# Conditioning weights in another order on VectorE, and the MLP weight sums taken later by ScalarE

### What is the reference?

```python
def _weight_quant(w):
    scale = 1.0 / jnp.clip(jnp.mean(jnp.abs(w)), 1e-05)
    return jnp.clip(jnp.round(w * scale), -1, 1) / scale

h = _bitlinear(silu(c), wa0, na0)
h = _hgrn_mlp(h, wa1, na1, wa2, na2)
h = _bitlinear(h, wa3, na3, ba3)
h = _rmsnorm(h, wr, 1e-06)
params = _bitlinear(h, wa4, na4, ba4)        # wa4 is 1536 x 1536
# the layer then uses wi, wf, wg, wo (256 x 256 each) and, last, wm1 (2048 x 256) and wm2 (256 x 1024)
```

### What does the change do?

In the first block one more `wa4` piece is rounded before the wait for the norm, VectorE clips pieces 5 and 11 (were 5 and 8), and it no longer sums `wm1` and `wm2`; only the four small layer weights are totalled there. In the second block ScalarE sums `wm1` as its first instruction and `wm2` in its first step of the third list; TensorE's first step adds them over partitions, and VectorE has two new small steps for mean and reciprocal. GpSimd sets one more constant. The `ORDER` strings have these steps added (one on TensorE, two on VectorE, one on ScalarE).

```diff
-        dve_sums = [("wa4", 1), ("wa4", 5), ("wm1", 0), ("wm2", 0)]
-        dve_pieces = (5, 8)
+        dve_sums = [("wa4", 1), ("wa4", 5)]
+        dve_pieces = (5, 11)
...
-            total_abs([w[0] for w in MAIN_W], 5)
+            total_abs(EARLY_W, 5)
...
-            round_to_magic("wa4", slice(4, 5))
+            round_to_magic("wa4", slice(4, 6))
             v.wait_ge(r_c, 5)
             seq.did(v.tensor_tensor(h[:, 0:12, :], h[:, 0:12, :], over_k(r, 12), ALU.mult))
-            quantise(4, 5, (5, 6))
-            round_to_magic("wa4", slice(7, 9))
+            quantise(4, 5, (6, 7))
+            round_to_magic("wa4", slice(8, 10))
             clip(5)
-            round_to_magic("wa4", slice(9, 12))
-            clip(8)
-            sum_abs(2)
-            sum_abs(3)
+            round_to_magic("wa4", slice(10, 12))
+            clip(11)
             seq.did(product(4, pT[:, :, :].rearrange("p b k -> p k b")))
...
-            for w, (name, k, n, _) in enumerate(MAIN_W):
+            for w, (name, k, n, _) in enumerate(MAIN_W[:len(EARLY_W)]):
...
-            for i, name in enumerate(LATE_W):
-                v.tensor_copy(late[:, i:i + 1], scale[:, WIDX[name]:WIDX[name] + 1])
...
+        def late_sum(act, i):
+            act.wait_ge(late_in[LATE_W[i]], 16)
+            _, k, n, _ = TERNARY[WIDX[LATE_W[i]]]
+            act.activation(wq[LATE_W[i]].rearrange("p k n -> p (k n)"), raw_late[LATE_W[i]], ACT.Abs,
+                           scale=1.0 / (k * P * n), accum_out=late_sums[:, i:i + 1]).then_inc(late_summed, 1)
...
         def vectors_tensor(pe):
+            pe.wait_ge(pool_consts, POOL_CONSTS)
+            pe.wait_ge(late_summed, len(LATE_W))
+            pe.matmul(psum[:, 0, 0:len(LATE_W)], ones[:, :].to_broadcast([P, P]), late_sums[:, :], start=True, stop=True).then_inc(late_total, 1)
+            yield
...
         def vectors_vector(v):
-            for name, i in late_pieces:
-                yield
+            means = wmean[:, len(EARLY_W):]
+            v.wait_ge(late_total, 1)
+            v.tensor_scalar(means, psum[:, 0, 0:len(LATE_W)], 1e-5, None, ALU.max).then_inc(late_scaled, 1)
+            yield
+            v.wait_ge(late_scaled, 1)
+            v.reciprocal(late[:, :], means).then_inc(late_scaled, 1)
+            yield
+            v.wait_ge(late_scaled, 2)
+            for piece, (name, i) in enumerate(late_pieces):
+                if piece:
+                    yield
...
         def vectors_scalar(act):
+            late_sum(act, 1)
+            yield
...
+            late_sum(act, 0)
             in_turn(evens_scalar(), odds_scalar(), vectors_scalar(act), order=ORDER["scalar"])
```

More of the change, by code:

```diff
@@ L47 @@
 LATE_W = ("wm1", "wm2")
+EARLY_W = [w[0] for w in MAIN_W if w[0] not in LATE_W]
 COND_NAMES = [w[0] for w in COND_W]
@@ L114, in freed, with weights_and_conditioning @@
         return self.sems[self.slot(job)][1]
-def weights_and_conditioning(nc, ins, wq, wmean, ident16, ident_bf, ident32, psum, params_dram, W, late, minus_magic,
+def weights_and_conditioning(nc, ins, wq, wmean, ident16, ident_bf, ident32, psum, params_dram, W, late_in, minus_magic,
                              lane, load_x, load_mod, load_norms):
@@ L185, in weights_and_conditioning @@
         for name, _, _, parts in TERNARY:
-            loaded[name] = [sem(f"loaded_{name}_{i}") for i in range(len(parts))]
+            loaded[name] = [late_in[name]] if name in LATE_W else [sem(f"loaded_{name}_{i}") for i in range(len(parts))]
         rows_a_in, rows_b_in = sem("rows_a_in"), sem("rows_b_in")
@@ L211, in weights_and_conditioning @@
         act_sums = [("wa0", 0), ("wa1", 0), ("wa2", 0), ("wa3", 0)] + [("wa4", i) for i in (0, 2, 3, 4)] + \
-                   [(w[0], 0) for w in MAIN_W if w[0] not in ("wm1", "wm2")]
-        dve_sums = [("wa4", 1), ("wa4", 5), ("wm1", 0), ("wm2", 0)]
-        dve_pieces = (5, 8)
+                   [(name, 0) for name in EARLY_W]
+        dve_sums = [("wa4", 1), ("wa4", 5)]
+        dve_pieces = (5, 11)
         pieces = {name: [slice(i, i + 1) for i in range(k)] if name in ("wa1", "wa3", "wa4", "wm1") else [slice(0, k)]
@@ L565, in _ @@
             seq.wait()
-            seq.did(v.reciprocal(scale[:, len(COND_W):], total[:, len(COND_W):]))
-            seq.did(v.tensor_copy(wmean, total[:, len(COND_W):]))
+            early = slice(len(COND_W), len(COND_W) + len(EARLY_W))
+            seq.did(v.reciprocal(scale[:, early], total[:, early]))
+            seq.did(v.tensor_copy(wmean[:, 0:len(EARLY_W)], total[:, early]))
             seq.wait()
@@ L581 @@
 POOL_WEIGHTS = (1, 2)
-POOL_CONSTS = 3
+POOL_CONSTS = 4
 L0_JOBS = (["qT0", "qT1", "qT2", "dq0", "dq1", "zi0", "zi1", "zf0", "zf1", "zg0", "zg1", "oT0", "oT1", "qTo",
@@ L613 @@
 ORDER = {
[L614 to L630, removed]
+    "tensor": "2000100010010100000000111101011101110011111110000001111110000000000020111100110112121101102100011010"
+              "0111101101101010111111111111001001111100111011001000010100110001111110111100111111111111011001011001"
+              "1111111111111100000000001010101100100111000010011011011100011111111111100001110110010000000110000001"
+              "1111111011011111111110010010011111111111111111110000100010001010011110000100011100011111001111111001"
+              "0101100100100110011000011001101101101011010011101011101110001111110100111010101011001101000010110110"
+              "1001110110100101010010011011000000010000111111010010010110101010100100000",
@@ new lines @@
+    "vector": "0000110111010101201010120101001010010000021010101010101100100011112101011120000100100101001001010101"
+              "0101010101010201001010101000112101210101101010000010110102011101100021010101010101010110101101111211"
+              "1001101101110102101010101010010101101010110101001101111100100010111100101110011101000000000000000001"
+              "0000000010000000010000000101111000000101010100000101000000000000000000000000000000000000000000000000"
+              "0100101110010001011111111000010110001000000000000000000001000000000001000000000100000000001000011110"
+              "0000000101101000001001000000000000000000000000000000000010101100101001010100110000100101111011101011"
+              "11110110110000110000001100",
@@ L631 @@
+    "scalar": "0000211110010200001110010000111121111000020111110000200011110001110010110011101101100100111011111111"
+              "0001010110101110100010111000011111101111111000000000001110011101100001100101011111000011000011111000"
+              "0111000011110111111111100001111000000100000101011111110100011001010110101010110111010111101010101010"
+              "101010101010101101010000100001111100111000000",
     "pool": "0000101111010001101011000011110000011010101010110011011201010000100011111011210111100010100000000000"
@@ L665, in carved, with layers @@
     return x, at + words
-def layers(nc, ins, out, wq, wmean, ident16, ident_bf, ident32, psum, c6_dram, params_dram, a_arena, W, nw, late, minus_magic,
+def layers(nc, ins, out, wq, wmean, ident16, ident_bf, ident32, psum, c6_dram, params_dram, a_arena, W, nw, late_in, minus_magic,
            a_in, norms_in, load_x, load_mod):
@@ L705, in layers @@
         late_rounded, late_signed = sem("late_rounded"), sem("late_signed")
+        late_summed, late_total, late_scaled = sem("late_summed"), sem("late_total"), sem("late_scaled")
+        late_sums, late, ones = sb("late_sums", [P, len(LATE_W)]), sb("late", [P, len(LATE_W)]), sb("ones_late", [P, 1])
         mod1_in = [sem(f"mod1_in{i}") for i in range(2)]
@@ L2072, in _ @@
                 pool.memset(tile[:, :], eps).then_inc(pool_consts, 1)
-            pool.wait_ge(pool_consts, len(epsilon))
+            pool.memset(ones[:, :], 1.0).then_inc(pool_consts, 1)
+            pool.wait_ge(pool_consts, POOL_CONSTS)
             def evens_pool():
@@ L2113, in build @@
         W = ctx.enter_context(nc.sbuf_tensor("W", [P, 2 * DC * HID + HC * D], F32))
-        late = ctx.enter_context(nc.sbuf_tensor("late", [P, len(LATE_W)], F32))[:, :]
+        late_in = {name: ctx.enter_context(nc.semaphore(f"late_in_{name}")) for name in LATE_W}
         minus_magic = ctx.enter_context(nc.sbuf_tensor("minus_magic", [P, 1], F32))
@@ L2128, in load_mod @@
             sp.dma_start(mod, params_dram[bass.ds(b, 1), :].rearrange("o n -> (o n)").partition_broadcast(P)).then_inc(mod_in, 16)
-        weights_and_conditioning(nc, ins, wq, wmean, ident16, ident_bf, ident32, psum, params_dram, W, late, minus_magic,
+        weights_and_conditioning(nc, ins, wq, wmean, ident16, ident_bf, ident32, psum, params_dram, W, late_in, minus_magic,
                                  a_arena[:, A_AT:], lambda sp: load_x(sp, first_tiles["xin"], a_in[0][0], 0),
                                  lambda sp: load_mod(sp, first_tiles["mod"], a_in[0][1], 0), load_norms)
-        layers(nc, ins, out, wq, wmean, ident16, ident_bf, ident32, psum, c6_dram, params_dram, a_arena, W, nw, late, minus_magic,
```

(1 more changed line is left out.)

### What did one profiled run look like?

One profiled execution on the slowest core, in us unless ns is written; L12 is line 12 of the kernel. 1 busy time (PEld: TensorE's weight loads), 2 busy tenths in 40 slices (PEclk: granted clock), 3 DMA queues, 4 the chain that ended last, 5 costly groups with the idle time before them and its releaser, 6 DMA issues.

```text
span 724.7 us, 8187 instructions
## 1 busy us (share of the span) xinstructions
PE 480.6 (66%) x2770; PEld 263.8 (36%) x2770; DVE 468.2 (65%) x1099; ACT 344.1 (47%) x516; POOL 191.3 (26%) x230
## 2 busy tenths in 40 slices
PE   1222027226855759768968677869578688898996
PEld 1222025112233433233654522436545511145575
DVE  2789799999898884688768768785439401046102
ACT  2985226524430358934404599523015399942210
POOL 1121442323475510316425112342360000003000
PEclk9999999655987788998997799979879679999999
DMA  9990600130012000000012000000100000000001
GB/s 349 416 312 35 238 5 1 46 128 1 0 17 73 15 2 0 2 1 1 0 48 69 2 1 0 1 1 0 36 9 1 2 0 1 1 1 1 0 1 58
DMA packets 23951, 34.01 MB, mean 47 GB/s; under 512 B 8545, under 2 KB 20442, under 8 KB 23650
## 3 DMA queue, kind: packets, MB, share of 16 engines
q1 hardware_dynamic: 23864, 33.43, 13.5%
q10 hardware_dynamic: 42, 0.01, 0.0%
HBM read 31.29 MB, written 2.15 MB: 46 GB/s over the span
## 4 chain that ended last, share of the span: by engine, by line
PE 43%; DVE 23%; ACT 11%; issue 7%; POOL 4%; SPq 1%; DMA 0%; PEldq 0%; DVEq 0%; ACTq 0%; POOLq 0%
PE banks L1614 8%; PE banks L1602 8%; PE banks L1457 6%; ACT b_arena L1799 5%; PE banks L1536 5%; PE banks L963 3%; PE banks L1524 3%; ACT a_arena L1799 2%; PE banks L1446 2%; PE banks L1583 2%; PE banks L1436 2%; PE banks L982 1%; PE banks L852 1%; DVE b_arena L1622 1%; DVE b_arena L1023 1%
## 5 line engine op out<-in xcount | busy, mean ns | idle before, releaser
L1799 ACT ACTIVATE b_arena<-banks 128x1024 f32<-128x1024 f32 x96 | 93.9, 1039 | 3.7 <-PE banks L1524 3.6
L828 ACT ACTIVATE junk<-a_arena 128x256 bf16<-128x256 f32 (+1 forms) x48 | 27.2, 571 | 88.3 <-DVE a_arena L1001 58.7
L1524 PE MATMUL banks<-b_arena 64*128 64x512 f16 x192 | 39.1, 415 | 23.0 <-ACT b_arena L1799 14.7
L1536 PE MATMUL banks<-b_arena 128*32 128x512 f32 x384 | 52.2, 622 | 1.2 <-DVE b_arena L1725 1.2
L852 PE MATMUL banks<-ident_bf,a_arena 128*128 128x128 bf16 x120 | 16.0, 281 | 44.4 <-DVE a_arena L1023 44.4
L1614 PE MATMUL banks<-W,b_arena 128*128 128x256 f32 x192 | 43.8, 380 | 0.1
L1602 PE MATMUL banks<-b_arena,W 128*128 128x512 f32 x96 | 43.0, 594 | 1.2 <-DVE b_arena L1633 1.2
L963 PE MATMUL banks<-a_arena 128*128 128x512 bf16 x96 | 34.1, 485 | 9.2 <-DVE a_arena L1180 5.5
L1457 PE MATMUL banks<-W,b_arena 128*128 128x512 f32 (+1 forms) x96 | 37.8, 551 | 3.4 <-DVE b_arena L1633 3.4
L1799 ACT ACTIVATE a_arena<-banks 128x1024 f32<-128x1024 f32 x32 | 33.3, 1040 | 12.2 <-PE banks L1524 9.6
L1614 PEld LDWEIGHTS banks<-W,b_arena 128*128 128x128 f32 x192 | 36.1, 190 | 7.2 <-issue 2.6
(11 more groups left out here) (363 smaller groups left out, 1259.0 us busy)
## 6 DMA issues: line engine op xcount, KB each, us to landing
big<-in_L_cond_wa SPq DMA_DIRECT2D x6, 1536.0 KB, 20.2
a_arena<-params_scratch SPq DMA_DIRECT2D x3, 768.0 KB, 5.0
W<-in_L_cond_wm SPq DMA_DIRECT2D x1, 2048.0 KB, 16.2
W<-in_L_cond_W SPq DMA_DIRECT2D x2, 1024.0 KB, 7.8
a_arena<-in_L_cond_wa SPq DMA_DIRECT2D x1, 1792.0 KB, 7.2
a_arena<-in_L_cond_wa SPq DMA_DIRECT2D x1, 1536.0 KB, 12.7
a_arena<-in_x SPq DMA_DIRECT2D x3, 512.0 KB, 3.9
b_arena<-in_L_cond_Wc SPq DMA_DIRECT2D x1, 1536.0 KB
```

What stands on the lines that cost most here:

```text
L828: return act.activation(junk[:, t * D:t * D + src.shape[-1]], src, ACT.Square, scale=width ** -0.5, accum_out=to)
L1524: last = pe.matmul(pair(job)[:, e, :], Kst[rows, GH // 2 * g + p, k * P:(k + 1) * P], Qst[rows, GH // 2 * g + p, :], start=True, stop=True)
L1536: last = pe.matmul(values_bank[2 * DH * j:2 * DH * (j + 1), :], Va[:, 2 * kp + a, GH * g + j, :], Pr[:, n % 2, 2 * a + j // 2, j % 2, :], ...
L1799: act.activation(Pr[:, n % 2, j, :, :], pair(job), ACT.Exp).then_inc(l1.freed(job), 1)
```

### How fast was the old version?

| what | value |
|---|---|
| time, median of 3 (lowest to highest) | 724.95 us (723.68 to 728.82) |
| profiled execution: its own time, its span | 726.46 us, 724.7 us |
| busy: PE, DVE, ACT, POOL | 480.6, 468.2, 344.1, 191.3 us |
| mean granted TensorE clock | 0.888 |

### What was predicted before the run?

VectorE was taken to bound the kernel where the change acts. Block start 6.45 us earlier, plus 0.3 us for small steps, gave about -6.2 us: 718.7 us forecast, range 715.0 to 722.5.

### Faster or slower?

| | before | after |
|---|---|---|
| time, median (lowest to highest) | 726.7 us (723.68 to 728.82, 4 runs) | 719.8 us (718.52 to 721.26, 4 runs) |
| profiled execution: its own time, its span | 726.46, 724.7 us | 719.57, 717.8 us |
| busy: DVE, ACT | 468.2, 344.1 us | 461.2, 349.6 us |
| mean granted TensorE clock | 0.888 | 0.885 |

What follows compares the result with a forecast made beforehand.

Steps and rivals of the forecast that it cites:

- The product of `wa4`: End of first block: without VectorE's 6.60 us of reductions and one rounding, it is read near 65.35, 7.0 us earlier.
- a rounding at 0.96 us: First block, VectorE: one rounding (2.87 us for three) moves from behind the first clip into the wait for the norm.
- The sums on ScalarE were to be the last link: End of first block: small-weight sums end near 67.0 instead of 69.9, totals near 67.7, a gain of 6.3, not 7.0.
- the second block to start 6.45 us sooner: End of first block: the signs that end it at 77.86 end near 71.4, a gain of 6.45 us.
- ScalarE's late sums: Second block: wm1 (4.0 us) fits 5.20 us of idle time, wm2 (2.0 us) fits after the first lane's sums.
- two small steps: Second block: VectorE, nearly always busy there, pays 0.15 us for each, 0.3 us in the sum.
- A mean clock lower by 2%: TensorE's 312 us of the chain: an earlier start brings less clock, costing 6.2 us, time about 725 us; no separate chance given.

### Why was the prediction right?

The main cause: VectorE made two sums of absolute values (6.60 us) between the last clip of the conditioning weight and the product that everything waited for, and those sums were not needed until long after. Taking them away gained only as much as ScalarE's side allowed, and the new order of the pieces moved that side out of the way as well: behind the next-to-last clip ScalarE has one sign and no longer three. The second block starts 6.39 us sooner behind the last common step of VectorE before the product (the one that makes `qTc`), and 6.29 us sooner behind its first rounding of `wa4`; the whole kernel was measured 6.5 us faster (ratio 0.9911, 0.9888 to 0.9934).

Neither part does this alone. How much sooner the second block starts, and the whole times:

| | from `qTc` | from the first rounding of `wa4` | whole time |
|---|---|---|---|
| new order of pieces alone | 0.79 us | 0.68 us | ratio 0.9992 (0.9976 to 1.0008) |
| sums moved alone | 3.46 us | 3.46 us | ratio 0.9947 (0.9928 to 0.9967) |
| both | 6.39 us | 6.29 us | ratio 0.9911 (0.9888 to 0.9934) |

0.79 and 3.46 make 4.25; the other 2.14 us (2.15 by the second column) are had only together. With the order alone, VectorE's sums are the last link and ScalarE ends over 4 us before them, so its two saved signs are idle time. With the sums alone, the last link is ScalarE, whose signs ended at 67.27 and whose four small sums at 70.33, and VectorE waits 1.72 us for the product. With both, ScalarE's sums end at 66.64 and TensorE waits 0.38 us for them.

Point by point:

- The product of `wa4` was to be read 7.0 us earlier: 65.14 against 72.32 is 7.18, of which 0.35 was gained ahead of `qTc`, so 6.83. Within the 7.0 was a rounding at 0.96 us; run by itself it was worth 0.79 behind `qTc`. A row's length is more than an instruction adds to a chain of them: three roundings took 2.79 us from the first one's start to the next instruction, not 2.87. The rounding was to move into time in which VectorE waited for the norm; that wait was 0.90 us and the rounding did not quite fit, which cost 0.10 us there.
- The sums on ScalarE were to be the last link, and the second block to start 6.45 us sooner: TensorE does wait for them, and the block starts 6.39 us sooner behind `qTc`, 6.29 with the 0.10 us. This was the step that mattered, since it takes the smaller of two gains and not the removed work.
- ScalarE's late sums were to fit into its idle time: they do. With them cut to 64 columns each, the stretch from the second block's start to the first scan's result stayed at 44.26 us. Their lengths were set too long, 4.0 and 2.0 us against 3.62 and 1.89, because the rate was taken from shorter instructions (1.50 us per 1536 columns) together with their fixed part; a sum over only 64 columns still takes 0.24 to 0.26 us. The Trainium skill, page "ScalarE: Activation LUTs", section "What ACT_TABLE_LOAD costs", gives an instruction with immediate scale and bias as 186 ns and 0.833 ns a column; an estimate by it is 3.60 us for 4096 columns and 1.89 us for 2048, and the trace agrees (3.62 and 1.89).
- VectorE was to pay 0.3 us for two small steps: the second block's start to the first scan's result grew by 0.08 us only (44.18 to 44.26), so this term was nearly four times too large. The steps are 0.15 and 0.16 us long, but each pushed the next instruction back by only 0.07 to 0.08 us, since it overlaps with its neighbours, and about half of that was made up before the first scan.
- A mean clock lower by 2% was to cost the whole gain: it did not come. The mean granted clock was 0.888 before and 0.885 after, and from the first scan on, the two profiled executions took 602.33 and 602.09 us to their ends. What the clock can do to a single execution is told below.

The mechanism was right, but two things made the numbers look closer than they were. The second block's earlier start was set 0.16 us too high (6.45 against 6.29) and the two small steps 0.22 us too high, and these two cancel: up to the first scan's result the trace gives 6.21 us and the forecast 6.15. And the forecast of 718.7 us stood on 724.95 us for the kernel before, whose median in the same set was 726.7 once a fourth run had come in; from 726.7 the same 6.2 us would have given 720.5. Measured were 719.8 us, a difference of 6.5 us by the ratio and 6.9 by the medians.

A faster home for the sums is not why it pays: cutting ScalarE's 5.51 us of sums to 0.50 us gained nothing up to the first scan. VectorE needed 6.60 us for 6144 columns, ScalarE 5.51 us. The Trainium skill, page "VectorE: DVE Perf Modes", section "The perf-mode tier table", says that a tensor_reduce runs at its single rate only, whatever the type; at the 0.96 GHz of that page's section "Specifications" an estimate for 6144 columns is 6.4 us, and the trace agrees within 0.2 us. But the 1.1 us between the engines is not what was gained: it is where the work stands. No run leaves the sums on VectorE and only takes them later, so that rival stands untested; VectorE was busy for 40.6 of the 44.2 us from the second block's start to the first scan's result, so it had little idle time to take them in.

### What carries over to other kernels?

Work taken off a path is worth the distance to the next link behind it, not its own length: look up when the other engines that feed the same wait are through, and move them too. Two changes that were worth 0.7 and 3.5 us alone were worth 6.3 us together, so a part that shows nothing by itself can still be the part that releases the other. To place the moved work, look for idle time that another engine ends (here 5.20 us, ended by VectorE) and for a consumer far behind (here 10 us).

### What did the runs show of the hardware?

An execution can lose 1.7 us at one place to the clock of TensorE, with the same instructions in the same order. Late in the kernel, at 657.98 us in the kernel before and at 655.68 us in the one with only the new order of pieces, TensorE starts the same eight and then sixteen matmuls. Windows of 5 us up to that start and from it, in the kernel before (stretch, length, busy time and count of PE, PEld, DVE, ACT, POOL, then granted clock, DMA share, GB/s), and its matmuls there:

```profile
652.98:657.98 5.00, 2.16 (x17) 1.73 (x17) 3.69 (x10) 0.39 (x1) 3.54 (x3) 1.00 0.00 0
657.98:662.98 5.00, 5.00 (x26) 4.35 (x27) 1.95 (x3) 1.92 (x2) 0.00 (x0) 1.00 0.02 3
```

```profile
657.98 1.09 PE L1436 MATMUL banks<-ident,b_arena 128*128 128x128 f32 x8 [0.42 <-DVE b_arena L1622]
658.90 3.62 PE L1583 MATMUL banks<-W,a_arena 128*128 128x256 f32 x16
```

The same with only the new order of pieces:

```profile
650.68:655.68 5.00, 2.16 (x17) 1.73 (x17) 3.69 (x10) 0.40 (x1) 3.54 (x3) 1.00 0.00 0
655.68:660.68 5.00, 5.00 (x20) 4.46 (x21) 1.53 (x2) 1.91 (x2) 0.00 (x0) 0.66 0.02 3
```

```profile
655.68 1.87 PE L1436 MATMUL banks<-ident,b_arena 128*128 128x128 f32 x8 [0.43 <-DVE b_arena L1622]
657.34 4.55 PE L1583 MATMUL banks<-W,a_arena 128*128 128x256 f32 x16
```

The granted clock of the second stretch is 0.66, a mixture of the full 2.4 GHz and the half, and the eight and sixteen matmuls take 0.78 and 0.93 us longer: 1.71 us. In the 5 us before, TensorE had been busy 2.16 us in both executions. In the run with ScalarE's late sums cut to 64 columns the two groups took 1.82 and 4.60 us, with the clock again at 0.66; in the kernel after and in the one with only the sums moved they took 1.09 and 3.62. In all five executions TensorE had been busy 2.15 or 2.16 of the 5 us before. The Trainium skill, page "TensorE: Matmul & The Clock Gate", section "What's actually happening", has the full clock as something that recent activity releases and the half as the resting state; the fall behind a sparse stretch agrees with it. But the same sparse stretch was followed by the fall in two executions and not in three, and what decides between them no run here shows.

The clock also gives such time back elsewhere. The first eight matmuls behind the first scan took 1.97 us at a granted clock of 0.50 in the kernel before and in the kernel after, and 1.24 us at 1.00 in the one with only the new order of pieces. This one started its second block within 0.03 us of the kernel before and yet came to the matmuls above 2.30 us sooner. Such differences are as large as the effects under study, so effects below 2 us are read here as distances between two marks of one trace, and not from whole spans.
